# Five more one-hot tables for the first three tiles of a DLRM kernel with compressed feature interactions

### What does this kernel compute?

```python
e = jnp.stack([tbl_f[ids[:, f]] for f in range(39)], axis=1)   # 2048 samples x 39 features x 16
x0 = h = e                                                     # tables have 1000 to 125000 rows
for W in (W0, W1):                                             # two layers of 128 channels
    h = jnp.einsum('bfd,bqd,hfq->bhd', x0, h, W.reshape(128, 39, -1))
    outs.append(h)
z = jnp.sum(jnp.concatenate(outs, axis=1), axis=2)             # 2048 x 256
h = jnp.concatenate([z, dense_ctx], axis=1)                    # 2048 x 272
y = relu(relu(h @ W_top1 + b1) @ W_top2 + b2) @ W_top3
```

### What was edited?

For tiles 0, 1 and 2 the five features of `EXTRA`, also tables of 1000 rows, are picked by one-hot matmuls, and 26 features are gathered; from tile 3 on 31 are gathered as before. Their tables are loaded to a part of Z and cut into three bf16 parts; the ids of all three tiles (983 KB, sent to every partition) and the tables (320 KB) are loaded ahead of the weights of layer 1. The one-hot rows of tiles 0 and 1 are built in the prologue, those of tile 2 in stage 1. The new buffers lie where H, HTH, ZT and others of later use are, and three staging buffers move to other places. The features are permuted to fit.

```diff
@@ constants
 SMALL = (4, 9, 13, 14, 15, 16, 18, 20)
-BIG = tuple(f for f in range(F) if f not in SMALL)
+EXTRA, LEAD = (23, 24, 30, 34, 35), 3
+CORE = tuple(f for f in range(F) if f not in SMALL + EXTRA)
+BIG = CORE + EXTRA
 ORDER = BIG + SMALL
-FIRST_PARTS = ((0, 24), (24, NBIG))
+FIRST_PARTS = ((0, 20), (20, NCORE))
+LEAD_CONVERT_AT, LEAD_BUILD_AT = 14, (6, 6, 7, 8, 8, 9, 10, 10)
@@ buffers
         H = sb("H", [P, P, D])
+        with ExitStack() as until:
+            idxb_extra = until.enter_context(nc.sbuf_tensor("idxb_extra", [P, LEAD, NX * P], I32))
+            W0P = until.enter_context(nc.sbuf_tensor("W0P", [P, PT, HID], F32))
+            WT2S = until.enter_context(nc.sbuf_tensor("WT2S", [P, TOP1 // P, TOP2], F32))
         HTH = sb("HTH", [P, NG, HID], F32R)
...
         B2 = sb("B2", [P, TOP2 // P])
+        with ExitStack() as until:
+            OHX = until.enter_context(nc.sbuf_tensor("OHX", [P, KT, NX, P], BF16))
+            TPX = until.enter_context(nc.sbuf_tensor("TPX", [P, KT, NX, D, 3], BF16))
+            idxs_extra = until.enter_context(nc.sbuf_tensor("idxs_extra", [P, NX * P], I16))
         ZT = sb("ZT", [P, 2, B])
...
+        zflat = Z[:, :, :].rearrange("p k n -> p (k n)")
+        TSX = zflat[0:VR, 0:KT * NX * D].rearrange("p (j s d) -> p j s d", j=KT, s=NX)
+        ohxbank = C_BANK[:, OH_HALF * 3 * D:(OH_HALF + NX) * 3 * D]
@@ SyncE, first loads
             sp.dma_start(TS, tsm.rearrange("p (j s d) -> p j s d", j=KT, s=NS)).then_inc(s_ts, 16)
+            sp.dma_start(TSX, tsx.rearrange("p (j s d) -> p j s d", j=KT, s=NX)).then_inc(s_tx, 16)
+            sp.dma_start(idxb_extra[:, :, :], xids.rearrange("o (t n) -> o t n", t=LEAD).partition_broadcast(P)
+                         ).then_inc(idxbx_ready, 16)
             for o, w in enumerate((w0a, w0b)):
@@ GpSimd
             for t in range(NT):
                 at_least(pool, part_l, t if t >= 2 else 0)
-                for f in range(NBIG):
+                for f in range(picked(t)):
...
+        def picked(t):
+            return NCORE if t < LEAD else NBIG
@@ ScalarE
+            def copy_extra(t):
+                act.wait_ge(ohx_filled, t + 1)
+                at_least(act, xt_filled, 2 * t)
+                A(X3[:, :, :, NCORE:NBIG].rearrange("p d s f -> p (d s) f"),
+                  ohxbank.rearrange("p (f x) -> p x f", f=NX), ACT.Copy).then_inc(ohx_copied, 1)
...
             A(tp[:, :, :, 1], ts, ACT.Copy).then_inc(ts_mid, 1)
+            act.wait_ge(s_tx, 16)
+            A(tpx_flat[:, :, :, 0], tsx_flat, ACT.Copy).then_inc(tx_high, 1)
+            act.wait_ge(tx_rest, 1)
+            A(tpx_flat[:, :, :, 1], tsx_flat, ACT.Copy).then_inc(tx_mid, 1)
             act.wait_ge(w0_summed, 1)
...
                         copy_small(n + 1, OH_AT.index(h))
+                        if n + 1 < LEAD and h == OH_AT[1]:
+                            copy_extra(n + 1)
@@ VectorE
+            def convert_extra(t):
+                dve.wait_ge(idxbx_ready, 16)
+                at_least(dve, ohx_built, KT * t)
+                nc.vector.tensor_copy(idxs_extra[:, :], idxb_extra[:, t, :]).then_inc(idxsx_ready, 1)
+            def build_extra(t, j):
+                if j == 0:
+                    dve.wait_ge(idxsx_ready, t + 1)
+                    at_least(dve, ohx_filled, t)
+                nc.vector.tensor_scalar(OHX[0:VR, j, :, :].rearrange("p s b -> p (s b)"), idxs_extra[0:VR, :],
+                                        IOTA[0:VR, j:j + 1], None, op0=ALU.is_equal).then_inc(ohx_built, 1)
...
             TT(tp[:, :, :, 2], ts, tp[:, :, :, 1], ALU.subtract).then_inc(ts_ready, 1)
+            dve.wait_ge(tx_high, 1)
+            TT(tsx_flat, tsx_flat, tpx_flat[:, :, :, 0], ALU.subtract).then_inc(tx_rest, 1)
+            convert_extra(0)
+            dve.wait_ge(tx_mid, 1)
+            TT(tpx_flat[:, :, :, 2], tsx_flat, tpx_flat[:, :, :, 1], ALU.subtract).then_inc(tx_ready, 1)
...
             for j in range(KT):
                 build(0, 1, j)
+            for j in range(KT):
+                build_extra(0, j)
             nc.vector.memset(XB[:, :, :, :, :].bitcast(F32), 0.0).then_inc(s_zero, 1)
             dve.wait_ge(oh_built, 2 * KT)
             convert(1)
-            for f0, f1 in FIRST_PARTS:
-                first_rest(0, f0, f1)
-                last_part(0, f0, f1)
+            convert_extra(1)
+            for j in range(KT):
+                build_extra(1, j)
+            for k in range(len(FIRST_PARTS)):
+                first_rest(0, k)
+                last_part(0, k)
             drain_first_xt()
...
+                    for t_extra in range(2, LEAD):
+                        if n == t_extra - 2 and h == LEAD_CONVERT_AT:
+                            convert_extra(t_extra)
+                        for j in range(KT):
+                            if n == t_extra - 1 and h == LEAD_BUILD_AT[j]:
+                                build_extra(t_extra, j)
@@ TensorE
+            def one_hot_extra(t):
+                pe.wait_ge(ohx_built, KT * (t + 1))
+                for s in range(NX):
+                    for j in range(KT):
+                        last = MM(ohxbank[:, 3 * D * s:3 * D * (s + 1)], OHX[0:VR, j, s, :],
+                                  TPX[0:VR, j, s, :, :].rearrange("p d x -> p (d x)"),
+                                  start=(j == 0), stop=(j == KT - 1))
+                last.then_inc(ohx_filled, 1)
...
+                    if n + 1 < LEAD and h == OH_AT[1]:
+                        one_hot_extra(n + 1)
                     one_hot(n + 1, OH_AT.index(h))
                 if n + 1 < NT and h in XT_AT:
                     if h == XT_AT[0]:
                         pe.wait_ge(oh_copied, 2 * n + 4)
+                        pe.wait_ge(ohx_copied, min(n + 2, LEAD))
                         pe.wait_ge(part_l, n + 3)
...
             pe.wait_ge(oh_copied, 1)
+            pe.wait_ge(tx_ready, 1)
+            one_hot_extra(0)
             one_hot(0, 1)
```

More of the change, by code:

```diff
@@ L42 @@
 SMALL = (4, 9, 13, 14, 15, 16, 18, 20)
-BIG = tuple(f for f in range(F) if f not in SMALL)
+EXTRA, LEAD = (23, 24, 30, 34, 35), 3
+CORE = tuple(f for f in range(F) if f not in SMALL + EXTRA)
+BIG = CORE + EXTRA
 ORDER = BIG + SMALL
-NS, NBIG = len(SMALL), len(BIG)
+NS, NX, NCORE, NBIG = len(SMALL), len(EXTRA), len(CORE), len(BIG)
 VOCAB, KT = 1000, 8
@@ L100, in at_least, with dlrm @@
         engine.wait_ge(semaphore, value)
-def dlrm(nc, ids, sids, tables, tsm, iota, sel, ident, w0a, w0b, comb, w1t, wt1, b1, wt2, b2, wt3, denset, y):
+def dlrm(nc, ids, sids, xids, tables, tsm, tsx, iota, sel, ident, w0a, w0b, comb, w1t, wt1, b1, wt2, b2, wt3, denset, y):
     ctx = ExitStack()
@@ L170, in dlrm @@
         TS = hflat[0:VR, 0:KT * NS * D].rearrange("p (j s d) -> p j s d", j=KT, s=NS)
[L171 to L176, removed]
+        wtdat = combat + (FULL + 1) * P
+        WTDS = gflat[0:DROWS, wtdat:wtdat + TOP1]
+        zflat = Z[:, :, :].rearrange("p k n -> p (k n)")
+        TSX = zflat[0:VR, 0:KT * NX * D].rearrange("p (j s d) -> p j s d", j=KT, s=NX)
         M1H, M1L = ZH[:, 0:4, :], ZL[:, 0:4, :]
@@ L204, in dlrm @@
         s_w0 = sem("w0_loaded")
-        s_ts = sem("small_tables_loaded")
+        s_ts, s_tx = sem("small_tables_loaded"), sem("extra_tables_loaded")
         s_w, s_w1, s_wt1 = sem("mlp_weights_loaded"), sem("w1_loaded"), sem("wt1_loaded")
@@ L211, in dlrm @@
         ts_high, ts_rest, ts_mid, ts_ready = sem("ts_high"), sem("ts_rest"), sem("ts_mid"), sem("ts_ready")
+        tx_high, tx_rest, tx_mid, tx_ready = sem("tx_high"), sem("tx_rest"), sem("tx_mid"), sem("tx_ready")
         s_top, s_topl = sem("mlp_high_ready"), sem("mlp_weights_ready")
@@ L216, in dlrm @@
         oh_built, oh_filled, oh_copied = sem("one_hot_built"), sem("one_hot_filled"), sem("one_hot_copied")
+        idxbx_ready, idxsx_ready = sem("extra_ids_loaded"), sem("extra_ids_ready")
+        ohx_built, ohx_filled, ohx_copied = sem("extra_built"), sem("extra_filled"), sem("extra_copied")
         gathered = [sem(f"gathered{s}") for s in range(2)]
@@ L259, in uses, with parts, part_no @@
             return 2 * step_pair(g) + (g + 6) // 7
+        def picked(t):
+            return NCORE if t < LEAD else NBIG
         def gathered_by(t):
-            own = (t // 2 + 1) * 16 * NBIG
+            own = 16 * sum(picked(k) for k in range(t % 2, t + 1, 2))
             return own - 16 * FIRST_PARTS[0][1] if t % 2 == 0 else own
+        def parts(t):
+            return FIRST_PARTS if t == 0 else ((0, picked(t)),)
+        def part_no(t, k):
+            return k if t == 0 else t + 1
         def split_at(n):
@@ L301, in _ @@
             sp.dma_start(COMB, comb.rearrange("p (t m) -> p t m", m=P)).then_inc(s_w0, 16)
-            sp.dma_start(WT2S, wt2.rearrange("(t p) m -> p t m", p=P)).then_inc(s_w, 16)
+            sp.dma_start(WT2S[:, :, :], wt2.rearrange("(t p) m -> p t m", p=P)).then_inc(s_w, 16)
             sp.wait_ge(s_zero, 1)
@@ L389, in drain_h, with first_part @@
```

(49 more changed lines are left out.)

### What did one profiled run look like?

One profiled execution on the slowest core, in us unless ns is written; L12 is line 12 of the kernel. 1 busy time (PEld: TensorE's weight loads), 2 busy tenths in 40 slices (PEclk: granted clock), 3 DMA queues, 4 the chain that ended last, 5 costly groups with the idle time before them and its releaser, 6 DMA issues.

```text
span 901.4 us, 15347 instructions
## 1 busy us (share of the span) xinstructions
PE 807.3 (90%) x5710; PEld 650.2 (72%) x5710; DVE 584.3 (65%) x888; ACT 523.9 (58%) x1026; POOL 559.2 (62%) x500
## 2 busy tenths in 40 slices
PE   0275697999999999999999999999999999999998
PEld 0243476878787868787878787887878787878785
DVE  3565675777767676867586767777776767573311
ACT  3143555575757475756575666666575757574744
POOL 6778787777777777877777777777777500000000
PEclk9668798999999999999999999999999999999999
DMA  9201111111111111111111020101111101000000
GB/s 257 93 7 21 29 21 27 28 30 33 30 36 28 38 29 38 25 41 23 44 20 47 16 50 14 49 14 30 33 30 36 27 8 46 18 15 20 20 1 0
DMA packets 37622, 30.97 MB, mean 34 GB/s; under 512 B 17350, under 2 KB 34246, under 8 KB 37420
## 3 DMA queue, kind: packets, MB, share of 16 engines
q1 hardware_dynamic: 21676, 25.90, 9.8%
q0 software_dynamic: 15872, 4.09, 4.3%
HBM read 19.43 MB, written 0.01 MB: 22 GB/s over the span
## 4 chain that ended last, share of the span: by engine, by line
PE 61%; POOL 12%; DVE 7%; ACT 7%; issue 6%; SPq 4%; DMA 3%; ACTq 0%
PE side_b L801 14%; POOL X L367 12%; PE acc L757 7%; PE acc L758 6%; PE acc L759 6%; PE ring L738 5%; SPq L320 4%; ACT Z L382 2%; DMA XB<-X 2%; PE side_a L795 2%; PE side_c L773 2%; DVE ZL L577 2%; DVE OH L603 2%; PE side_c L765 2%; DVE X L587 2%
## 5 line engine op out<-in xcount | busy, mean ns | idle before, releaser
L367 POOL DMA_INDIRECT X<-tbl,idx x496 | 559.0, 1127 | 154.1 <-issue 150.9
L382 ACT ACTIVATE Z<-ring 128x512 f32<-128x512 f32 (+1 forms) x416 | 248.6, 599 | 108.1 <-PE ring L738 49.7
L569 DVE CAST ZH<-Z 128x1024 fp32r<-128x1024 f32 x192 | 134.8, 702 | 182.4 <-ACT Z L382 182.3
L577 DVE TENSOR_TENSOR ZL<-Z,ZH 128x1024 fp32r<-128x1024 f32 x192 | 233.9, 1218 | 1.3
L757 PE MATMUL acc<-ZH,W0H 128*128 128x512 f32 x384 | 223.3, 581 | 9.4 <-DVE ZL L577 9.3
L801 PEld LDWEIGHTS side_b<-G,W 128*128 128x128 f32 x1248 | 153.6, 192 | 7.3
L738 PE MATMUL ring<-XT,SEL 117*128 117x512 bf16 x384 | 156.1, 409 | 0.0
L801 PE MATMUL side_b<-G,W 128*128 128x128 f32 x1248 | 154.1, 275 | 0.0
L759 PE MATMUL acc<-ZH,W0L 128*128 128x512 f32 x384 | 152.7, 398 | 0.0
L758 PE MATMUL acc<-ZL,W0H 128*128 128x512 f32 x384 | 152.6, 398 | 0.0
L757 PEld LDWEIGHTS acc<-ZH,W0H 128*128 128x128 f32 x384 | 76.5, 199 | 22.1 <-DVE ZL L577 18.7
(11 more groups left out here) (118 smaller groups left out, 1047.9 us busy)
## 6 DMA issues: line engine op xcount, KB each, us to landing
XB<-X SPq DMA_DIRECT2D x512, 20.0 KB
idxb<-sids SPq DMA_DIRECT2D x16, 512.0 KB, 3.8
X<-tbl,idx POOLq DMA_INDIRECT x496, 5.9
W<-w1t SPq DMA_DIRECT2D x1, 2496.0 KB, 14.5
G<-sel SPq DMA_DIRECT2D x1, 526.5 KB
G<-w0a SPq DMA_DIRECT2D x1, 512.0 KB, 8.5
G<-w0b SPq DMA_DIRECT2D x1, 512.0 KB, 10.9
ZT<-wt SPq DMA_DIRECT2D x1, 512.0 KB, 11.9
```

The source lines that it names most:

```text
L367: nc.gpsimd.indirect_dma_start(out=X[:, t % 2, f * D:(f + 1) * D], out_offset=None, in_=tables[f], in_offset=bass.IndirectOffsetOnAxis(ap= ...
L382: A(Z[0:rows, zslots(g).start + k, :], ring[u % BANKS][0:rows, :], ACT.Square).then_inc(z_done, 1)
L569: nc.vector.tensor_copy(ZH[:, slots(g), :], Z[:, zslots(g), :]).then_inc(zh_done, 1)
L577: TT(ZL[:, slots(g), :], Z[:, zslots(g), :], ZH[:, slots(g), :].bitcast(F32), ALU.subtract).then_inc(zl_done, 1)
```

### How long did it take before?

| | before |
|---|---|
| median of 3 runs | 901.91 us (900.08 to 902.51) |
| profiled execution | 903.24 us, its span 901.4 us |
| PE, DVE, ACT, POOL busy over the span | 807.3, 584.3, 523.9, 559.2 us |

### What was expected?

The prediction took the gathers to bound tiles 0 to 2 and computation the later stages. Relief of -17 us, prologue +9 and added stage work +5 summed to -3 us, giving 898.5 us, range 889 to 906.

### Did it help?

New time over old: 0.9961, so close to no change.

The changed kernel takes 899.06 us (median of 8 runs, 895.34 to 902.47) against 901.53 us before on the same chip: ratio 0.9961, 95% interval 0.9943 to 0.9979, so 0.4% faster. The profiled execution took 897.31 us, its span 895.5 us; that of before lies 1.7 us above its median and this one 1.8 us under, so the 5.9 us between the two spans are more than the medians show.

What follows compares the result with a forecast made beforehand.

Steps and rivals of the forecast that it cites:

- The gathers bind tiles 0 to 2: Tiles 0 to 2: 93 gathers run unbroken from 3.70 to 138.4 us, 1.42 us each, and TensorE waits for them.
- The relief is worth 17 us, from two waits of 10 and 7 us: Stages 0 and 1: 15 fewer gathers save 21 us at tile 2, but slack gives back only 10 plus 7 us.
- The prologue becomes VectorE's and starts stage 0 some 9 us late: Prologue: loads, table cutting and two sets of builds, less VectorE idle time, start stage 0 some 9 us after 51.2.
- The loads ahead of the weights delay these by about 5 us: Prologue: 1.3 MB of new loads ahead of the layer-1 weights, at 240 GB/s, delay these by about 5 us.
- Cutting the tables costs 2.5 us more, each set of builds 3.3 us: Prologue: cutting puts ScalarE and VectorE in sequence for 2.5 us; each set of eight 640-column builds takes 3.3 us.
- Builds and picks in stages 0 and 1 cost 5 us: Stage 1 bears 3.3 us of builds on VectorE, plus two picks of 40 matmuls with copies: about 5 us together.
- The sum, -3 us: Whole kernel: -17 us relief, +9 us prologue, +5 us builds and picks give -3 us; chance of faster 0.54.
- The strongest counter-case, a prologue late by 15 us and an end at 906 us,: Prologue: loads and cutting delay stage 0 by 15 us or more, no slack left, end about 906 us; slower: chance 0.23.

### Why was the prediction right, and which terms were mis-sized?

The cause of the outcome: 15 gathers fewer are worth 19.5 us by themselves (with the five features left out altogether the kernel took 883.43 us against 902.90 before), and the one-hot work put in their place takes 14.7 us of that back (898.08 us with it, on the same chip). Most of that, 12.4 us, is paid before stage 0 begins: it starts at 59.64 us with the work and at 47.21 us without. The forecast, 898.5 us with most of the gain from the gathers eaten by the prologue and by stages 0 and 1, came within 0.6 us of the measured 899.06 us. The mechanism was right; that the number came so close is partly luck, since single terms were off by 1 to 4 us and in both directions.

- *The gathers bind tiles 0 to 2.* Right. Before, ScalarE waited 24.9 us for gathers in four places (two of them in the prologue, for tile 0); after, for none, and GpSimd waits 15.1 us for a slot of the buffer X.
- *The relief is worth 17 us, from two waits of 10 and 7 us.* Too small: measured 19.5 us. The two waits were sized well: with the five features left out, stage 0 up to the turn of tile 1 took 9.5 us less (36.42 against 45.88) and the stretch from there to the turn of tile 2 took 7.6 us less (41.26 against 48.83). The missing term is a third one: the forecast took the start of stage 0 as fixed in the relief, but with 26 gathers tile 0 was itself ready earlier, and stage 0 began 4.0 us earlier (47.21 against 51.20). The three add up to 21.0 us in the traces, of which that of the kernel before lies 1.7 us above its median. The changed kernel could not use the third, since its VectorE came to the parts of tile 0 only at 53.16 us, against 40.58 without the added work.
- *The prologue becomes VectorE's and starts stage 0 some 9 us late.* Right in what happens, and near in size: 8.6 us (59.80 against 51.20). The size is partly luck: the forecast's own terms for the prologue (5 us for the loads, 2.5 for the tables, 6.6 for two sets of builds, less 3.3 of idle time that they fill) add up to 10.8 us and not to 9. In the traces VectorE comes to the parts of tile 0 13.0 us later than before (53.16 against 40.15), and 4.4 us of that come back, mostly because its wait for the last gathers of tile 0 (3.90 us before) is gone. Against the kernel without the added work the 12.4 us divide by the starts of VectorE's operations: 6.5 us when the rest of the layer-1 weights is cut (33.36 against 26.87; 5.5 of it are there when the weights are summed, 26.30 against 20.80, and 1.0 is the cutting of the tables), 2.6 for the builds of tile 0, and about 3.1 for the ids and builds of tile 1; the small rest is the wait for ids.
- *The loads ahead of the weights delay these by about 5 us.* Right in the trace, and somewhat larger: the sum of the weights began at 26.53 us instead of 20.22, 6.3 us later. With the tables and ids loaded behind the weights it began at 20.41 us. The Trainium skill (DMA: Bandwidth & Descriptors, "Two DMAs through the same engine are not ordered") says that within one queue of one DMA engine the descriptors start in order; these two traces agree, as the weights came later where they stood behind.
- *Cutting the tables costs 2.5 us more, each set of builds 3.3 us.* Mis-sized. The cutting showed 1.0 us, most of it hidden under waits, and eight builds of 640 columns took 2.63 us, no more than the 2.61 of eight of 512: scaling by columns was wrong here.
- *Builds and picks in stages 0 and 1 cost 5 us.* Mis-sized, too large as far as the traces show: from the start of stage 0 to the turn of tile 2 the changed kernel took 2.1 us longer than the one with the five features left out (79.75 against 77.68 us). Stage 1 took 2.8 us longer (44.08 against 41.26 us between the turns of tiles 1 and 2), and stage 0 0.7 us less (35.67 us with its pick, 36.42 without). The work alone is not isolated by this, since the granted clock differed: in the middle of stage 0 it was 0.50 without the work (70 to 75 us) and 1.00 with it (80 to 85 us), and after the turn of tile 1 it was 1.00 without (85 to 90 us) and 0.66 with it (95 to 100 us).
- *The sum, -3 us.* In the traces the terms that were too small and too large offset one another only in part: both traces of the changed kernel turn tile 2 some 6 us earlier than before (139.87 and 139.39 against 145.91), and they keep that lead to the last tile (756.49 and 756.00 against 762.50) and to the end (spans of 895.5 and 894.9 us against 901.4). The medians moved by 2.5 us in one comparison and 4.8 in the other. A trace is one execution: that of the kernel before lies 1.7 us above its median, those of the changed kernel 1.8 and 1.3 us under theirs, so these traces overstate the gain. Why executions of one kernel scatter, over 2.4 to 7.4 us here, was not settled.
- *The strongest counter-case, a prologue late by 15 us and an end at 906 us,* did not come: it was late by 8.6 us. That lateness alone need not slow the kernel: with the one-hot work added and all 31 gathers kept, stage 0 started at 61.97 us and the kernel took 903.93 us against 902.90, at most 0.36% more by its interval.

### What carries over to other kernels?

Work moved off a bound engine is paid where it lands: it cost about 1 us while the gathers bound and 14.7 us once they did not, so price the new path to the same point (here the start of stage 0), not only the old one that is cut. Loads that a first stage needs should stand ahead of loads for extra work: that order gave 2.8 us between the medians here. Extra work for a later tile should not stand in an engine's stream ahead of what starts the first tile; here the ids and builds of tile 1 delayed stage 0 by about 3.1 us, and moving them was not tried. Read the gain both at a marker in the trace and in the medians: a trace is one execution, and it can show 6 us where the medians show 2.5.

### What did the runs show of the hardware that was not expected?

One earlier start of stage 0 lost part of its lead at a lower TensorE clock. In a second trace of the changed kernel (stage 0 starts at 59.64 us) and in that of the kernel with the new loads behind the weights (56.07 us), TensorE waited 2.90 us for the same operand in the middle of stage 0. The first matmul after that wait took 0.50 us in the changed kernel, at the higher level (2.4 GHz; granted clock 1.00 from 80 to 85 us), and 0.80 us in the other, where the stretch from 80 to 85 us has a granted clock of 0.54, nearly all at the lower level (1.2 GHz):

```profile
81.18 0.50 PE L836 MATMUL acc<-ZH,W0H 128*128 128x512 f32 x1 [2.90 <-DVE ZL L624]
```

```profile
78.40 0.80 PE L836 MATMUL acc<-ZH,W0H 128*128 128x512 f32 x1 [2.90 <-DVE ZL L624]
```

The two levels are those that the Trainium skill gives (TensorE: Matmul & The Clock Gate, "What's actually happening"), and the granted clocks of 1.00 and 0.54 agree with them: the one is full, the other little above half. Up to the turn of tile 1 stage 0 took 2.07 us longer in the kernel with the loads behind the weights. Of these, 0.8 us came before the wait, where the first matmul of 0.39 us came 11.9 us after the start of stage 0 instead of 11.1, and 1.3 us after it.

All six traces have this wait, of 2.88 to 2.90 us. Three took 0.79 or 0.80 us for the first matmul after it: the kernel before, the one with the five features left out and the one with the loads behind the weights, whose stage 0 starts at 51.20, 47.21 and 56.07 us. The other three, with starts at 59.64, 59.80 and 61.97 us, took 0.50 us, and in the last of them the clock fell a little later (0.50 from 86 to 91 us). A wait of equal length was thus followed at once by a slower clock in half of the traces; whether the time of the start decides it was not tried, and which of the two a kernel meets was not controlled here.
